# Each part of the split q and k written to DRAM once, and repeated by the reads

**Profile.** How to read it: one execution, slowest core, us unless ns; L and a number is a source line. 1 busy time by engine, 2 the same in 40 slices (tenths; PEclk the granted TensorE clock), 3 DMA queues, 4 the chain that set the end, 5 groups by cost and what they waited for, 6 DMA issues and landing times. The chain is left out here.

```text
span 484.6 us, 8578 instructions; the slowest of 8 cores (473.1 to 484.6 us)
## 1 busy us (share of the span) xinstructions
PE 421.6 (87%) x2958; PEld 299.5 (62%) x2958; DVE 321.1 (66%) x806; ACT 264.9 (55%) x663; POOL 70.5 (15%) x138
## 2 busy tenths in 40 slices
PE   3899999999999978989674878889958999999994
PEld 2466757776779557988352655656734666777543
DVE  2489898999874736688675867887342766772117
ACT  3455677686666556564234856788622422215770
POOL 2114335235221102211350000000010000000000
PEclk9999999999999989899898879999995999999999
DMA  5976000000000290000269899999578470000000
GB/s 132 235 181 175 23 22 3 22 24 22 1 23 23 64 262 2 1 0 1 44 202 231 184 228 261 262 281 275 126 216 288 123 119 1 1 1 6 1 0 23
DMA packets 66904, 49.53 MB, mean 102 GB/s; under 512 B 7271, under 2 KB 62619, under 8 KB 66715
## 3 DMA queue, kind: packets, MB, share of 16 engines
q1 hardware_dynamic: 65806, 48.19, 39.0%
q10 hardware_dynamic: 864, 0.79, 0.5%
q0 software_dynamic: 192, 0.01, 0.0%
HBM read 30.81 MB, written 18.09 MB: 101 GB/s over the span
## 5 line engine op out<-in xcount | busy, mean ns | idle before, releaser
L1766 ACT ACTIVATE c_prob<-c_pS,c_low 128x128 f32<-128x128 f32 (+1 forms) x64 | 34.8, 544 | 19.7 <-DVE c_low L1670 19.4
L2277 ACT ACTIVATE d_hid<-d_pX 128x512 f32<-128x512 f32 x32 | 18.9, 600 | 43.8 <-PE d_pX L2347 43.8
L1880 PE MATMUL c_pT<-c_ident,c_prob 128*128 128x128 f32 x160 | 30.8, 293 | 2.8 <-ACT c_probT L1773 2.2
L2347 PE MATMUL d_pX<-d_xnT,wup 128*128 128x512 f32 x64 | 31.7, 608 | 0.3 <-ACT d_hid L2277 0.3
L2358 PE MATMUL d_pX<-d_wdown,d_hid 128*128 128x128 f32 x224 | 29.6, 279 | 0.0
L1026 PE MATMUL a_pG<-a_projected,a_wg 128*128 128x512 f32 x48 | 25.5, 614 | 3.5 <-DVE a_act_in L532 3.4
L2358 PEld LDWEIGHTS d_pX<-d_wdown,d_hid 128*128 128x128 f32 x224 | 27.0, 192 | 1.9 <-issue 1.0
L1874 PE MATMUL c_pS<-k_terms,q_terms 128*128 128x128 bf16 (+1 forms) x64 | 20.6, 327 | 5.8 <-ACT c_prob L1766 5.5
L2296 ACT ACTIVATE d_probT<-d_pX 128x512 f32<-128x512 f32 (+1 forms) x48 | 20.9, 570 | 8.4 <-PE d_pX L2391 5.0
L757 ACT ACTIVATE a_prob<-a_pS,a_low 128x128 f32<-128x128 f32 (+3 forms) x32 | 16.9, 529 | 15.4 <-DVE a_low L544 15.4
L1033 PE MATMUL a_pU<-a_projected,a_wu 128*128 128x512 f32 x48 | 24.8, 599 | 0.1
(11 more groups left out here) (450 smaller groups left out, 1125.7 us busy)
## 6 DMA issues: line engine op xcount, KB each, us to landing
band_dram<-c_prob SPq DMA_DIRECT2D x32, 192.0 KB, 4.6
c_rel<-rel_dram SPq DMA_DIRECT2D x26, 192.0 KB, 5.2
rel_dram<-c_by_place SPq DMA_DIRECT2D x16, 256.0 KB, 5.6
c_band<-band_dram SPq DMA_DIRECT2D x16, 256.0 KB, 4.8
x_all<-x SPq DMA_DIRECT2D x8, 256.0 KB, 5.2
rel_dram<-a_beside SPq DMA_DIRECT2D x8, 256.0 KB, 4.0
ln_rows<-a_ln SPq DMA_DIRECT2D x8, 256.0 KB, 2.4
wup<-L_upT SPq DMA_DIRECT2D x8, 256.0 KB, 6.4
```

Source lines behind the costliest of these rows:

```text
L1766: act.activation(prob[:, h % 3, at_prob(n):at_prob(n) + k_of(n)], pS[:, n % SB, 0:k_of(n)], ACT.Exp, bias=low[:, n:n + 1], scale=-1.0, acc ...
L1880: last = pe.transpose(pT[:, bank_of["item", n], u * P:(u + 1) * P], prob[:, n // NT % 3, at_prob(n) + u * P:at_prob(n) + (u + 1) * P], ide ...
L2277: act.activation(hid[:, e % 2, c, :], up_bank(n), ACT.Gelu).then_inc(hid_made.sem, 1)
L2347: pe.matmul(up_bank(n), wup[:, e, c * P:(c + 1) * P], xnT[:, :], start=True, stop=True).then_inc(up_ready.sem, 1)
```

**Old kernel.**

- median of 3 runs: 487.45 us (485.93 to 518.64)
- profiled execution, its own time: 486.79 us
- span of its slowest core (core 5): 484.6 us
- spans of the 8 cores: 473.1 to 484.6 us
- TensorE matmul busy: 421.6 us, 87%
- VectorE, ScalarE busy: 321.1 us, 264.9 us
- transfers: 49.53 MB, mean 102 GB/s
- reads and writes of DRAM: 30.81 MB, 18.09 MB
- layer 2, roughly: 236 to 350 us of the span
- layer 3, roughly: 360 us to the end

**Task.**

```python
# layer 2: 16 heads of width 8
q, k, v = jnp.split(x @ w_attn, 3, axis=2)          # (B, 16, T, 8) each
rk, rv = embk[rel], embv[rel]                       # rel = tril(t - s)
att = einsum('bhtd,bhsd->bhts', q, k) * scale + einsum('bhtd,tsd->bhts', q, rk)
att = softmax(where(causal, att, -inf))
y = einsum('bhts,bhsd->bhtd', att, v) + einsum('bhts,tsd->bhtd', att, rv)
# layer 3: 16 heads of width 8, rotary on half of q and k; the ffn has 8 experts, top 2
q, k = concat([q_c, rope(q_e)]), concat([k_c, rope(k_e)])
att = softmax(where(causal, einsum('bhqd,bhkd->bhqk', q, k) / sqrt(8), -inf))
y = einsum('bhqk,bhkd->bhqd', att, v)
```

**Patch.** Each part goes to DRAM once, into a tensor of 3 x 8 rows. A read of a chunk becomes three, each of which repeats what it needs: for q, part 0 three times (one part read with a stride of 0), part 1 twice, part 2 once; for k, parts 0 to 2, parts 0 and 1, part 0. The bytes read stay the same, those written are halved. Each part has a semaphore of its own, and q's reads of chunk 0 wait for theirs part by part. In layer 2 k's reads of chunks 2 and 3 move one turn later (from turns 1 and 3 to turns 2 and 4).

```diff
@@ -158,27 +158,36 @@
     eng.tensor_tensor(parts[2], rest, parts[1], ALU.subtract).then_inc(made.sem, 1)
 
 
-TERM_ROWS = len(TERMS)
+PARTS = 3
 CHUNK = 4
 CHUNKS = HN // CHUNK
-
-
-def send_terms(eng, dram, parts, made, side, sem, which=(0, 1, 2)):
+Q_RUNS = ((0, 0, 0, 3), (3, 1, 0, 2), (5, 2, 0, 1))
+K_RUNS = ((0, 0, 1, 3), (3, 0, 1, 2), (5, 0, 0, 1))
+TERM_LOADS = len(Q_RUNS) + len(K_RUNS)
+
+
+def send_part(eng, dram, parts, j, sem):
 
     whole = dram[:, :]
-    for j in which:
-        eng.wait_ge(*made[j])
-        for n, of in enumerate(TERMS):
-            if of[side] == j:
-                dst = bass.AP(whole.tensor, whole.offset + n * HD * HN * S, [[S, HN], [HN * S, HD], [1, S]])
-                eng.dma_start(dst, parts[:, j, :]).then_inc(sem, 16)
-
-
-def load_terms(eng, dst, dram, chunk, sem):
-
+    dst = bass.AP(whole.tensor, whole.offset + j * HD * HN * S, [[S, HN], [HN * S, HD], [1, S]])
+    eng.dma_start(dst, parts[:, j, :]).then_inc(sem, 16)
+
+
+def load_run(eng, dst, dram, run, chunk, sem):
+
+    n, part, step, count = run
     heads = slice(chunk * CHUNK, (chunk + 1) * CHUNK)
-    src = dram[:, chunk * CHUNK * S:(chunk + 1) * CHUNK * S]
-    eng.dma_start(dst[0:KR6, heads, :].rearrange("r h t -> r (h t)"), src).then_inc(sem, 16)
+    whole = dram[:, :]
+    src = bass.AP(whole.tensor, whole.offset + part * HD * HN * S + chunk * CHUNK * S, [[step * HD * HN * S, count], [HN * S, HD], [1, CHUNK * S]])
+    eng.dma_start(dst[n * HD:(n + count) * HD, heads, :].rearrange("r h t -> r (h t)"), src).then_inc(sem, 16)
+
+
+def load_terms(eng, qs, q_dram, ks, k_dram, chunk, sem):
+
+    for run in Q_RUNS:
+        load_run(eng, qs, q_dram, run, chunk, sem)
+    for run in K_RUNS:
+        load_run(eng, ks, k_dram, run, chunk, sem)
 
 
 def ffn_views(rows):
@@ -1394,7 +1403,7 @@
         out_bank = lambda n: pS[:, (2, 0)[n], :]
 
         total_at = lambda n: n % NT * 32 + n // NT
-        q_dram, k_dram = [nc.dram_tensor(f"c_{n}", (KR6, HN * S), BF16).ap() for n in ("q_terms", "k_terms")]
+        q_dram, k_dram = [nc.dram_tensor(f"c_{n}", (PARTS * HD, HN * S), BF16).ap() for n in ("q_terms", "k_terms")]
 
         band_dram = kept.band_dram
 
@@ -1416,7 +1425,7 @@
         loaded, first_loaded, places_loaded, pool_set, dve_set = [m.sem(n) for n in ("loaded", "first_loaded", "places_loaded", "pool_set", "dve_set")]
         spread, wide_spread = m.sem("spread"), m.sem("wide_spread")
         q_first, k_first = m.ev("q_first"), m.ev("k_first")
-        q_sent, k_sent = m.sem("q_sent"), m.sem("k_sent")
+        q_sent, k_sent = [[m.sem(f"{n}{j}") for j in range(PARTS)] for n in ("q_sent", "k_sent")]
         terms_read = [m.sem(f"terms_read{c}") for c in range(CHUNKS)]
         WINDOWS = len(windows())
         by_slot = lambda n, of=1: [Event(m, f"{n}{slot}", 16 * of) for slot in range(SLOTS)]
@@ -1551,18 +1560,22 @@
                     sp.dma_start(band[:, h % 3, :, :], skewed(band_dram, h)).then_inc(band_read[h % SLOTS].sem, 16)
 
 
-                send_terms(sp, q_dram, qp, (q_first.at(1), q_split.at(1), q_split.at(2)), 0, q_sent)
+                for j, made in enumerate((q_first.at(1), q_split.at(1), q_split.at(2))):
+                    sp.wait_ge(*made)
+                    send_part(sp, q_dram, qp, j, q_sent[j])
                 send_rel(0)
                 send_rel(1)
-                sp.wait_ge(q_sent, 16 * TERM_ROWS)
-                load_terms(sp, qs, q_dram, 0, terms_read[0])
-                sp.wait_ge(k_sent, 16 * TERM_ROWS)
-                load_terms(sp, ks, k_dram, 0, terms_read[0])
+                for j, run in enumerate(Q_RUNS):
+                    sp.wait_ge(q_sent[j], 16)
+                    load_run(sp, qs, q_dram, run, 0, terms_read[0])
+                for sent in k_sent:
+                    sp.wait_ge(sent, 16)
+                for run in K_RUNS:
+                    load_run(sp, ks, k_dram, run, 0, terms_read[0])
                 read_rel(0)
                 send_rel(2)
                 read_rel(1)
-                load_terms(sp, qs, q_dram, 1, terms_read[1])
-                load_terms(sp, ks, k_dram, 1, terms_read[1])
+                load_terms(sp, qs, q_dram, ks, k_dram, 1, terms_read[1])
                 for turn in range(HN + 2):
                     if turn + LEAD < HN:
                         send_rel(turn + LEAD)
@@ -1571,8 +1584,11 @@
                     if turn + LEAD - 1 < HN:
                         read_rel(turn + LEAD - 1)
                     if turn in (1, 3):
-                        load_terms(sp, qs, q_dram, turn // 2 + 2, terms_read[turn // 2 + 2])
-                        load_terms(sp, ks, k_dram, turn // 2 + 2, terms_read[turn // 2 + 2])
+                        for run in Q_RUNS:
+                            load_run(sp, qs, q_dram, run, turn // 2 + 2, terms_read[turn // 2 + 2])
+                    if turn in (2, 4):
+                        for run in K_RUNS:
+                            load_run(sp, ks, k_dram, run, turn // 2 + 1, terms_read[turn // 2 + 1])
                     if 0 <= turn - 2 < HN:
                         read_band(turn - 2)
                 for dst, src in weights3:
@@ -1734,10 +1750,12 @@
                         act.wait_ge(*of_head(rel_sent, h - 2))
                     act.copy(by_place[:, h % 2, :, :], pA[:, :].rearrange("p (t r) -> p t r", t=NT)).then_inc(places_kept.sem, 1)
 
-                k_made = (k_first.at(1), k_split.at(1), k_split.at(2))
-                send_terms(act, k_dram, kp, k_made, 1, k_sent, which=(0,))
+                act.wait_ge(*k_first.at(1))
+                send_part(act, k_dram, kp, 0, k_sent[0])
                 keep_places(0)
-                send_terms(act, k_dram, kp, k_made, 1, k_sent, which=(1, 2))
+                for j in range(1, PARTS):
+                    act.wait_ge(*k_split.at(j))
+                    send_part(act, k_dram, kp, j, k_sent[j])
                 keep_places(1)
                 act.wait_ge(*proj_ready.at(3))
                 act.wait_ge(*vz_cleared.at(1))
@@ -1821,7 +1839,7 @@
                     if h == LEAD:
                         pe.wait_ge(spread, 16 * len(TERMS))
                     if h >= LEAD and (h == LEAD or h % CHUNK == 0):
-                        pe.wait_ge(terms_read[h // CHUNK], 32)
+                        pe.wait_ge(terms_read[h // CHUNK], 16 * TERM_LOADS)
                     for t in range(NT):
                         cut = slice(t * P, (t + 1) * P)
                         if h < LEAD:
@@ -1939,7 +1957,7 @@
                         last = pe.matmul(pS[:, 1, t * P:(t + 1) * P], spread_t[:, t, :], invT[:, :], start=True, stop=True)
                     last.then_inc(inv_spread.sem, 1)
 
-                pe.wait_ge(terms_read[0], 32)
+                pe.wait_ge(terms_read[0], 16 * TERM_LOADS)
                 pe.wait_ge(*v_kept.at(1))
                 for n in range(ITEMS + 3):
                     if n % NT == 0 and n // NT + LEAD < HN:
@@ -2020,10 +2038,10 @@
 
         spread_bank = lambda t: (X[0], X[1], X[2], X[5])[t]
         out_bank = lambda n: X[3 + n]
-        q_dram, k_dram = [nc.dram_tensor(f"d_{n}", (KR6, HN * S), BF16).ap() for n in ("q_terms", "k_terms")]
+        q_dram, k_dram = [nc.dram_tensor(f"d_{n}", (PARTS * HD, HN * S), BF16).ap() for n in ("q_terms", "k_terms")]
 
         loaded, pool_set = m.sem("loaded"), m.sem("pool_set")
-        q_sent, k_sent = m.sem("q_sent"), m.sem("k_sent")
+        q_sent, k_sent = [[m.sem(f"{n}{j}") for j in range(PARTS)] for n in ("q_sent", "k_sent")]
         terms_read = [m.sem(f"terms_read{c}") for c in range(CHUNKS)]
         stats_made = m.ev("stats_made")
         centred, rstd_made, xn_made = m.ev("centred"), m.ev("rstd_made"), m.ev("xn_made")
@@ -2080,13 +2098,21 @@
                     sp.dma_start(dst, src).then_inc(loaded, 16)
                 sp.dma_start(wdown[:, :, :], w["L3_downT"]).then_inc(down_loaded, 16)
 
-                send_terms(sp, q_dram, qp, (q_first.at(1), q_split.at(1), q_split.at(2)), 0, q_sent)
-                send_terms(sp, k_dram, kp, (k_first.at(1), k_split.at(1), k_split.at(2)), 1, k_sent)
-                sp.wait_ge(q_sent, 16 * TERM_ROWS)
-                sp.wait_ge(k_sent, 16 * TERM_ROWS)
-                for c in range(CHUNKS):
-                    load_terms(sp, qs, q_dram, c, terms_read[c])
-                    load_terms(sp, ks, k_dram, c, terms_read[c])
+                for j, made in enumerate((q_first.at(1), q_split.at(1), q_split.at(2))):
+                    sp.wait_ge(*made)
+                    send_part(sp, q_dram, qp, j, q_sent[j])
+                for j, made in enumerate((k_first.at(1), k_split.at(1), k_split.at(2))):
+                    sp.wait_ge(*made)
+                    send_part(sp, k_dram, kp, j, k_sent[j])
+                for j, run in enumerate(Q_RUNS):
+                    sp.wait_ge(q_sent[j], 16)
+                    load_run(sp, qs, q_dram, run, 0, terms_read[0])
+                for sent in k_sent:
```

(5 more changed lines are left out.)

**Forecast.** Layer 2 was taken as bound by full transfers, engines waiting for rel and q and k rows. Gains of 2 + 1 us at the head and 1 from the clock, less 1 in the turns: 487.45 to 484.5 us, range 480.5 to 488.5.

**Outcome.** Change in run time: +0.62%.

The changed kernel took 490.01 us against 487.47 us before (medians of 20 runs each), a ratio of 1.0062 with a 95% interval of 1.0038 to 1.0085: about 3 us slower, where 3 us faster was forecast. In some executions, whatever the kernel, pairs of cores show a lower TensorE clock, mostly from about 259 us on (0.81 instead of 1.00), so of two experiments no ratio can be used and that of a third (three even reads) is likely too high, and the kernels are also compared by gaps inside layer 2 and by the mean span of those dies, groups of four cores, whose cores all kept a mean clock above 0.94.

The account below looks back on a forecast made before the run.

Parts of the forecast that it names:

- Chunk 1 lands sooner: Layer 2, head of the stage: chunk 1's reads keep their issue time near 259 but land sooner; 1 us gained.
- The turns: Layer 2, turns 1 to 4: four more issues a chunk, about 0.42 us each, can delay rel reads; 1 us lost.
- never idle there: Layer 2, turns 1 to 4: SyncE's queue, which takes the added issues, was said never to be idle.
- The gain at the head: Layer 2, start: the first rel read leaves about 1 us sooner through a shorter backlog; first scores 2 us sooner.
- The chain by way of the rel write: Layer 2, start: first rel write leaves at 248, not 249.3; ScalarE's 2.8 us wait shrinks, feed-forward ends 1.4 us earlier.
- the earlier rel read: Layer 2, start: the first rel read, issued at 255.12 before, leaves about 1 us sooner.
- the 3.3 us of traffic: Layer 2: six writes of 128 KB removed, 0.77 MB, at 230 GB/s 3.3 us of traffic ahead of everything later.
- The low-clock stretches: Layer 2, after the stalls: a shorter stretch at low clock; 1 us gained.
- Layer 3: Layer 3: nothing waits for the parts, as TensorE runs expert matmuls until the first scores; counted at zero.
- The rival named: Layer 2: delayed issues cost rel reads of turns 3 and 5 1.3 us each, low clock 2 us; 489 us, no chance given.

Follow-up runs that it names:

- three even reads: Changed kernel's single writes, three reads a side and chunk, each 16 rows at half a row's pitch on all 16 engines, output not the reference's: 1.0104 of before.
- one read a side: Changed kernel's single writes and later k turns, but one 48-row read a side and chunk at half a row's pitch, output not the reference's: 0.9976 of before.

**Why the prediction was wrong.**

**The main cause.** The kernel lost 0.62% (1.0038 to 1.0085) in layer 2, first of all because the reads that repeat q's parts run on few DMA engines. With one 48-row read on 16 engines a side, each engine carried 12 KB of q for a chunk; the repeated reads use 3, 2 and 8 engines (the semaphore events of a chunk show it) and, if they begin on the same engines, put 68 KB on the two fullest. In the last microsecond before the second chunk lands the transfers were at a share of 0.90 before, and at 0.30 and 0.28 in two profiles of the changed kernel. The second chunk lands late, and TensorE's wait for it rose from 2.3 to 5.1 and 5.0 us, mean of the cores. With the terms put in another order, so that each read is a plain run of rows, the bytes and the number of reads being the same, that wait was 1.8 and 2.0 us in two profiles. On one chip the mean span of a core was then 478.3 us, against 481.2 in the changed kernel and 478.3 before; on another chip it was 1.1 us above before. The chunk landed 3 us sooner than in the changed kernel, counted from the first minimum of head 0: 1.6 to 1.9 us of it lie between the last issue and the landing, 1.3 to 1.4 us in issues that end sooner, as a repeated read also takes longer to issue (0.62 us a read of q against 0.46). With only the shape of q's reads changed in the kernel before, on 3 engines, the wait was 5.1 us again and the kernel took 1.023 times as long (1.0138 to 1.0323), about half of it lost in layer 3. "Rules for kernel authors" on the page "DMA: Bandwidth & Descriptors" of the Trainium skill says that a leading zero-stride repeat of c copies confines a DMA to at most c engines; the 3 and 2 engines here agree.

**"Chunk 1 lands sooner": the step that failed.** The prediction had it that the second chunk's reads, issued by the same time near 259 us, would land sooner behind fewer writes, and its sum has 1 us for it. Neither half held. On core 5 the last of them was issued by 260.9 us instead of 258.9, and the chunk landed at 266.5 instead of 265.6. On the mean core the chunk landed 6.4 and 6.2 us after the first minimum of head 0, where it had been 3.7 us. Six issues end later than two, and from the last of them to the landing it still took 6.5 us, hardly less than the 6.9 before, where reads in plain runs took 4.6 and 4.9. The prediction counted bytes over all 16 engines, and never asked onto how many engines a read of three times 8 rows goes. The gap between the first minima of heads 0 and 1 went from 4.5 to 7.1 us, 2.6 us lost where a gain was counted.

**The turns cost more than 1 us.** Four more issues a chunk on SyncE's queue were charged 1 us. With the changed kernel's reads kept for the last two chunks alone the stage from head 0 to 15 took 76.1 us against 74.1 with one read a side, so 2.0 us. Few engines are not all of that: three reads a side that each use all 16 engines brought heads 4 to 8 to 24.6 us against 22.4, with VectorE waiting 10.4 us for rel instead of 7.0, and a mean span of 480.0 us against 478.3 before. Sign and place were right, the size was about half. The queue was not "never idle there", as the prediction says: on core 5 SyncE waited 9.1 us between 258 and 300 us for ScalarE's rows and probabilities before, and 6.6 us after. k's reads in later turns were not tried by themselves; the kernel with one read a side has them too, and its 22.4 us stand against 21.2 before.

**The gain at the head was over-sized.** Two us were forecast for the first scores. Where TensorE's granted clock was 1.00 between 250 and 254 us, the time from the normalised x to the end of the feed-forward fell from 21.6 us (four cores) to 20.7 (three cores), 0.9 us, and the first minimum came 1.3 us sooner. Where it was 0.50 to 0.57, the end of the feed-forward was at 23.5 us before (four cores) and after (five), and the first minimum 0.4 us later. Averaged over the cores the first minimum came 23.6 us after the normalised x before, and 23.5 and 23.0 in the two profiles after. The chain by way of the rel write was right (ScalarE's 2.8 us wait for it on core 5 is gone). But the cores at the slow clock gained nothing by it, and the six reads of chunk 0 ate the earlier rel read, which left 0.3 us sooner on core 5 and 1.3 and 0.7 us later on the mean core, counted from the normalised x. Halving the writes with one read a side kept was worth a ratio of 0.9976 (0.9932 to 1.0021), some 1.2 us, and 1.0 us of the mean span, not the 3.3 us of traffic that they are.

**The low-clock stretches grew instead of shrinking.** One us was counted for a shorter low-clock stretch after the stalls. Between the first minima of heads 0 and 15 a core spent 9.0 us at a granted clock of 0.50 before, and 13.2 and 13.7 us in the two profiles after. With the halved writes and one read a side it was 6.4 us. So the step had its sign right for fewer writes, and failed with the one on chunk 1. What the added stretches cost by themselves was not measured.

**Layer 3 was right.** It was counted at zero, and from its first statistics to its first minimum it took 27.5 us before and 27.2 and 27.9 in the two profiles of the changed kernel, though its last chunk arrives 6.7 us after its last issue. TensorE has expert matmuls to run meanwhile. With q's reads on 3 engines, 64 KB each, that cover was no longer enough: TensorE waited 3.9 us there, mean of the cores (2.9 on core 5).

**The rival named** (delayed issues falling on the rel reads, 489 us) came near the time, but by a part of the mechanism only. The larger part was not among the rivals.

**What stays open.** Why three even reads a side, all on 16 engines, cost what they did. On one chip the mean span of a core was 480.0 us with them, 481.2 in the changed kernel and 478.3 with reads in plain runs on 12, 16 and 8 engines and as many issues. So the number of issues alone does not set the cost, and the engines alone do not either. The intervals of the ratios of the two kernels overlap.

**What to carry to other kernels.**

Before a read is split or made to repeat its source, write down for each piece how many engines its outermost dimensions allow and how many KB that puts on the fullest; the piece is done when that engine is, not when the bytes over sixteen are. A transfer saved is worth what waits for it, here about 1 us of 3.3, while more issues on a queue can delay what stands behind them: three even reads for one took the stage from 74.1 to 77.4 us. If data must be repeated, look for an order in which each read is one plain run of rows: reordering the six terms did that at no cost in bytes.

**What the runs showed of the hardware.**

- A repeated read cost more to issue. In layer 3, means of all cores in a second profile, q's read of one part three times took 0.72 us of SyncE's queue, that of one part twice 0.64 and the plain one 0.46; k's three reads, of the same sizes, 0.34 to 0.38. As plain runs of rows q's three took 0.35 to 0.44.
- k's pattern of 3 x 8 rows, whose two dimensions join into 24 plain rows, went to 12 engines, the same pattern with a stride of 0 to 3. The source's numbers of rows are the same.
- Two engines alone moved 49 GB/s, some 24 each. All 16 at once, reading 4 KB rows, moved 158 to 164 GB/s, some 10 each. So few engines lose less than their number says: by these rates 68 KB on an engine would take 2.8 us, an estimate.
- At the start of layer 2 the granted clock was 1.00 on some cores and near 0.5 on others in the same execution (0.50 to 0.57 on cores 2, 3, 6 and 7 before, between 250 and 254 us). Those cores ended the feed-forward some 2 us later, 23.5 against 21.6 us after the normalised x.
- On core 5 of the changed kernel TensorE was idle from 261.6 to 266.6 us, waiting for the second chunk. Its granted clock fell to 0.50 at 262.5 and stayed there until 269, so also for the first 2.4 us of work after the wait.
